# Causal 16-head attention on one core: four heads at a time in 32-row and 32-column tiles, divided after the value product

### Which function is being tuned?

```
def _L2_attn_ref(x, norm_w, Wq, bq, Wk, bk, Wv, bv, Wo, bo):
    xn = x * rsqrt(mean(x * x) + EPS) * norm_w
    q = (xn @ Wq.T + bq) in 16 heads of 8;  k and v likewise
    scores = q @ k.T / sqrt(8), -inf above the diagonal
    out = softmax(scores) @ v, heads side by side
    return xn + out @ Wo.T + bo
x = x + _L2_attn_ref(_layernorm(x), ...)
```

### Which lines change?

Heads go in four groups of four. Group j holds heads j, j+4, j+8 and j+12: head 4r+j uses 8 of the 32 rows of row group r. Only 4 masked copies of the query are made (`qm`), and a score product reads 32 rows of them, one product per row group, each into its own bank S[r]. The four score banks are not doubled. VectorE's new operation reads a score bank, adds the mask, multiplies by -SCALE, writes the probabilities' tile and keeps the row minimum; ScalarE exponentiates in place, without row sums. Value products have 32 weight columns each and write 32 rows of O; beside each runs one with a constant of ones that gives the sum of the probabilities in the other half of O, and VectorE divides once a batch. The 12 transposes of a group go in three fills of a bank: two ahead of the value products of the group before, one after the batch's projections. The bias of v is folded into the output bias, which GpSimd adds to X; GpSimd also norms the tokens.

```diff
-        q16 = [st.sb(f"q16{y}", [P, H, N]) for y in Y]
-        vm = [st.sb(f"vm{y}", [P, TPB, H * SHIFT]) for y in Y]
+        qm = [st.sb(f"qm{y}", [P, J, N]) for y in Y]
+        vm = [st.sb(f"vm{y}", [P, TPB, J * SHIFT]) for y in Y]
...
+        S = [st.ps(f"S{r}", [P, 512]) for r in range(GROUPS)]
+        T = [st.ps(f"T{s}", [P, 512]) for s in range(2)]
...
             @block.vector
+                def shift(grp):
+                    b, j, y = grp
+                    dve.wait_ge(s_ready, count(grp))
...
+                    for r in range(GROUPS):
+                        for u, part in ((0, slice(0, P)), (1, slice(P, 3 * P))):
+                            causal = mask[:, 2 * P:] if u == 0 else mask[:, P:]
+                            last = nc.vector.tensor_tensor_reduce(prob[j][:, r, part], S[r][:, part], causal, -SCALE, BIG,
+                                                                  ALU.add, ALU.min, bias[j][:, r, u:u + 1])
+                    last.then_inc(shifted, 1)
+                def save(grp, f):
+                    dve.wait_ge(fill_ready[f], count(grp))
+                    nc.vector.tensor_copy(fill_of(probT[grp[1] % 2], f), T[f % 2][:, :]).then_inc(fill_saved[f], 1)
+                def divide(b):
+                    dve.wait_ge(pv_done, (b + 1) * J)
+                    nc.vector.reciprocal(den_inv[:, :], O[:, N:2 * N]).then_inc(inverted, 1)
+                    dve.wait_ge(inverted, b + 1)
+                    nc.vector.tensor_tensor(oT[:, :], O[:, 0:N], den_inv[:, :], ALU.mult).then_inc(oT_saved, 1)
...
+                    now, _, earlier, oldest = at
+                    if now is not None:
+                        shift(now)
+                    if earlier is not None:
+                        save(earlier, 1)
+                        save(earlier, 2)
+                    if oldest is not None and oldest[1] == J - 1:
+                        divide(oldest[0])
+                    if now is not None and now[1] == J - 1 and not first:
+                        add_out(now[0] - 1)
             @block.tensor
+                def scores(grp, before):
+                    b, j, y = grp
+                    if j == 0:
+                        pe.wait_ge(qm_ready, b + 1)
+                    if before is not None:
+                        pe.wait_ge(shifted, count(before))
+                    for u in range(TPB):
+                        for r in range(GROUPS):
+                            rows = slice(RG * r, RG * (r + 1))
+                            o = S[r][:, 0:P] if u == 0 else S[r][:, P:3 * P]
+                            last = nc.tensor.matmul(o, qm[y][rows, j, u * P:(u + 1) * P], kT[y][rows, 0:(u + 1) * P],
+                                                    start=True, stop=True)
                     last.then_inc(s_ready, 1)
...
+                def weigh(grp, first):
+                    b, j, y = grp
+                    t = probT[j % 2]
+                    if j == 0:
+                        pe.wait_ge(v_saved, b + 1)
+                        if not first:
+                            pe.wait_ge(oT_saved, b)
+                        nc.tensor.matmul(O[:, :], blank[:, 0:P], blank[:, :], start=True, stop=False)
+                    for u in range(TPB):
+                        for r in range(GROUPS):
...
+                            nc.tensor.matmul(O[rows, u * P:N], vm[y][:, u, j * P + RG * r:j * P + RG * (r + 1)], p,
+                                             start=False, stop=False)
+                        for r in range(GROUPS):
...
+                            last = nc.tensor.matmul(O[rows, N + u * P:2 * N], g.c("quarter_cols")[:, RG * j:RG * (j + 1)], p,
+                                                    start=False, stop=(j == J - 1 and u == 1))
...
+                    if now is not None:
+                        scores(now, before)
+                    if earlier is not None:
+                        turn_waits(earlier)
+                        turn(earlier, 0)
+                        turn(earlier, 1)
+                    if oldest is not None:
...
+                        weigh(oldest, isinstance(oldest[0], int) and oldest[0] == 0)
...
+                    if earlier is not None:
+                        pe.wait_ge(fill_saved[0], count(earlier))
+                        turn(earlier, 2)
             @block.scalar
+                def exps(grp, rows):
...
+                            last = nc.scalar.activation(prob[j][:, r, part], prob[j][:, r, part], ACT.Exp, scale=-1.0,
+                                                        bias=bias[j][:, r, u:u + 1])
+                def save(grp):
+                    act.wait_ge(fill_ready[0], count(grp))
+                    nc.scalar.copy(fill_of(probT[grp[1] % 2], 0), T[0][:, :]).then_inc(fill_saved[0], 1)
...
             @block.gpsimd
+                def norm_tokens(b):
+                    nc.gpsimd.tensor_tensor(x0[:, :, :], batch_of(b), spread(g.mean, b), ALU.subtract).then_inc(x0_step, 1)
...
+                    nc.gpsimd.tensor_tensor(x0[:, :, :], x0[:, :, :], spread(scale, b), ALU.mult).then_inc(x0_step, 1)
...
+                    nc.gpsimd.tensor_tensor(xn[:, :, :], x0[:, :, :], every_token(w[:, cols["norm"]]), ALU.mult).then_inc(xn_ready, 1)
+                    nc.gpsimd.tensor_tensor(batch_of(b), batch_of(b), every_token(bo_all[:, :]), ALU.add).then_inc(x0_step, 1)
...
+                    nc.gpsimd.tensor_tensor(batch_of(b), batch_of(b), xn[:, :, :], ALU.add).then_inc(xn_added, 1)
                 def queries(b, y):
+                    pool.wait_ge(q_saved, b + 1)
                     pool.wait_ge(qk_saved, b + 1)
+                    nc.gpsimd.tensor_tensor(qm[y][:, :, :], qT[:, :].unsqueeze(1).broadcast_to([P, J, N]),
+                                            g.c("quarter").unsqueeze(2).broadcast_to([P, J, N]), ALU.mult).then_inc(qm_ready, 1)
...
                 with pool.Fori(0, BATCH // 2 - 1) as it:
                     queries(it * 2 + 1, 1)
+                    norm_tokens(it * 2 + 2)
```

More of the change, by code:

```diff
@@ L2377, in step @@
+                def step(at, first, last):
+                    now, _, earlier, oldest = at
                     if now is not None:
                         shift(now)
-                def between(b, i, y, first, last):
-                    if i == 1 and not last:
-                        norm_tokens(b + 1)
-                    if i == 3 and not first:
-                        add_out(b - 1)
-                run(dve, start, step, between)
+                    if earlier is not None:
[5 more added lines that the diff above has]
+                        add_out(now[0] - 1)
@@ L2387, in _ @@
+                run(dve, start, step)
                 add_out(BATCH - 1)
@@ L2480, in between @@
-                def between(b, i, y, first, last):
-                    if i == 2 and not first:
-                        project_out(b - 1)
-                    if i == 3 and not last:
-                        if not first:
-                            pe.wait_ge(out_added, b)
-                        turn_tokens(b + 1)
-                    if i == 4 and not last:
-                        project_qk(b + 1)
-                    if i == 5 and not last:
-                        project_v(b + 1)
-                run(pe, start, step, between)
+                        turn_waits(earlier)
@@ L2533, in start, with step @@
                     save_qk(0, 0)
-                    act.wait_ge(cast, 4)
+                    act.wait_ge(set_up, 5)
                     save_v(0, 0)
-                def step(now, before, earlier):
+                def step(at, first, last):
+                    now, before, earlier, oldest = at
+                    if now is not None and not last:
+                        b, j, y = now
+                        if j == 1:
+                            save_tokens(b + 1)
+                        if j == 2:
+                            save_qk(b + 1, 1 - y)
+                        if j == 3:
+                            if not first:
+                                act.wait_ge(pv_done, b * J)
+                            save_v(b + 1, 1 - y)
@@ L2538, in step @@
                     if before is not None:
[L2539 removed]
+                        exps(before, (0, 1))
                     if earlier is not None:
                         save(earlier)
[L2543 to L2551 removed]
@@ L2553, in _, with batch_of, spread, every_token @@
-                run(act, start, step, between)
-                save_out(BATCH - 1)
+                    if before is not None:
+                        exps(before, (2, 3))
+                run(act, start, step)
             @block.gpsimd
             def _(pool):
+                def batch_of(b):
+                    return g.X[:, bass.ds(b * TPB, TPB), :]
+                def spread(a, b):
+                    return a[:, bass.ds(b * TPB, TPB)].unsqueeze(2).broadcast_to([P, TPB, D])
+                def every_token(a):
```

(1 more changed line is left out.)

286 lines of the change are left out of this document (122 added, 164 removed).

### Where does the old version spend its time?

How to read it: one execution, slowest core, us unless ns; L and a number is a source line. 1 busy time by engine, 2 the same in 40 slices (tenths; PEclk the granted TensorE clock), 3 DMA queues, 4 the chain that set the end, 5 groups by cost and what they waited for, 6 DMA issues and landing times. The chain is left out here.

```text
span 8359.4 us, 129902 instructions
## 1 busy us (share of the span) xinstructions
PE 7119.4 (85%) x45388; PEld 5240.2 (63%) x45388; DVE 4621.3 (55%) x13501; ACT 2557.3 (31%) x5805; POOL 1408.2 (17%) x1383
## 2 busy tenths in 40 slices
PE   6769969999999999999999988998799789700289
PEld 3548857777777777777777766874588644300154
DVE  7666645555555555555555545665666651389730
ACT  2323323333333333333333322332354322300132
POOL 0001112222222222222222220110111100001100
PEclk8779979999999999999999988999899899855599
DMA  0000010000000000000000000000000000100000
GB/s 19 3 30 15 15 63 0 0 0 0 0 0 0 0 0 0 0 0 0 0 0 0 0 21 17 15 20 0 3 0 0 10 14 0 35 36 1 20 14 10
DMA packets 24079, 75.61 MB, mean 9 GB/s; under 512 B 1816, under 2 KB 15912, under 8 KB 21808
## 3 DMA queue, kind: packets, MB, share of 16 engines
q1 hardware_dynamic: 23984, 74.54, 2.5%
HBM read 63.00 MB, written 11.53 MB: 9 GB/s over the span
## 5 line engine op out<-in xcount | busy, mean ns | idle before, releaser
L1474 PEld LDWEIGHTS l1a_m_bank<-l1a_m_W,l1a_m_Y 128*128 128x128 f32 (+1 forms) x6144 | 731.2, 183 | 329.0 <-DVE l1a_m_W L1835 218.3
L1835 DVE TENSOR_TENSOR l1a_m_W<-l1a_m_bank,const 128x256 f32<-128x256 f32 x768 | 326.1, 425 | 1059.6 <-PE l1a_m_bank L1464 1059.6
L1637 ACT COPY l1a_m_Y<-l1a_m_bank 128x512 f32<-128x512 f32 x768 | 449.9, 586 | 1211.9 <-PE l1a_m_bank L1454 1194.1
L1464 PEld LDWEIGHTS l1a_m_bank<-l1a_m_X,l1a_m_NT 128*128 128x128 f32 (+1 forms) x6144 | 693.6, 183 | 112.2 <-issue 111.2
L1474 PE MATMUL l1a_m_bank<-l1a_m_W,l1a_m_Y 128*128 128x64 f32 (+1 forms) x6144 | 743.2, 264 | 11.4 <-DVE l1a_m_W L1835 1.9
L1464 PE MATMUL l1a_m_bank<-l1a_m_X,l1a_m_NT 128*128 128x64 f32 (+1 forms) x6144 | 741.1, 264 | 0.8 <-ACT l1a_m_X L1633 0.8
L1842 DVE TENSOR_TENSOR l1a_m_X<-l1a_m_X,l1a_m_bank 128x256 f32<-128x256 f32 (+1 forms) x768 | 324.0, 422 | 522.8 <-PE l1a_m_bank L1474 514.3
L1406 PE MATMUL l1a_m_bank<-l1a_folded,l1a_m_xpad 128*128 (+1 forms) x1024 | 556.9, 626 | 0.7 <-ACT l1a_m_fade L1625 0.7
L1396 PE MATMUL l1a_m_bank<-l1a_folded,l1a_m_xpad 128*128 (+1 forms) x1024 | 516.8, 607 | 6.3 <-POOL l1a_m_xpad L1702 2.2
L3028 PE MATMUL l3a_h_mix<-l3a_w,l3a_h_oT 128*128 128x128 f32 x64 | 16.5, 440 | 573.9 <-DMA l3a_h_oT<-l3a_o 564.8
L1454 PEld LDWEIGHTS l1a_m_bank<-const,l1a_m_X 128*128 128x128 f32 x3072 | 356.5, 141 | 219.3 <-DVE l1a_m_X L1842 193.2
(11 more groups left out here) (498 smaller groups left out, 15880.0 us busy)
## 6 DMA issues: line engine op xcount, KB each, us to landing
l1f_a_places<-l1f_place SPq DMA_DIRECT2D x32, 512.0 KB, 3.5
l1f_w<-in_w_l1f SPq DMA_DIRECT2D x2, 4172.0 KB
l3a_qkv<-l3a_a_qkv SPq DMA_DIRECT2D x16, 384.0 KB, 2.6
l3a_s_qkv<-l3a_qkv SPq DMA_DIRECT2D x3, 2048.0 KB
l3f_w<-in_w_l3f SPq DMA_DIRECT2D x2, 2888.0 KB
l2f_w<-in_w_l2f SPq DMA_DIRECT2D x2, 1928.0 KB
l1a_w<-in_w_l1a SPq DMA_DIRECT2D x1, 2080.5 KB
l1a_p_raw<-in_w_l1a_qkv SPq DMA_DIRECT2D x1, 2048.0 KB
```

The costliest lines, as they stand in the source:

```text
L1464: last = nc.tensor.matmul(bank[u][0][live(k), hh * HALF:(hh + 1) * HALF], NT[u][:, hh, live(k)], left(X[u][:, hh, :], k), start=True, stop ...
L1474: last = nc.tensor.matmul(bank[u][1][live(k), hh * HALF:(hh + 1) * HALF], Y[u][:, hh, live(k)], W[u][:, hh, :], start=True, stop=True)
L1637: nc.scalar.copy(flat(Y[u]), bank[u][2][:, :]).then_inc(Y_saved[u], 1)
L1835: nc.vector.tensor_tensor(W[u][:, :, :], bank[u][0][:, 0:HG * HALF].rearrange("p (h t) -> p h t", h=HG), g.c("level")[:, k * HALF:(k + 1) ...
```

### What were the times without the change?

| | |
|---|---|
| median of three executions | 8355.94 us (8339.14 to 8360.43) |
| profiled execution, first to last instruction | 8359.4 us |
| own time of the profiled execution | not listed apart from its span |
| PE busy | 7119.4 us, 85% |
| DVE busy | 4621.3 us, 55% |
| ACT busy | 2557.3 us, 31% |
| POOL busy | 1408.2 us, 17% |
| mean granted TensorE clock | 0.915 of 2.4 GHz |
| the changed stage, statistics included | 5908.7 to 6573.5 us |

### What was predicted before the run?

TensorE was taken as the bound. Four steps of 4.63, 2.35 once a batch and 1.1 of waiting gave 22.0 us a batch; 16 batches with start and tail, 376 us against 640.3, so 8092 us, range 8050 to 8185.

### Faster or slower?

New time over old: 0.9641, so faster.

The changed kernel takes 8054.5 us (median of four runs, 8046.8 to 8060.0), the kernel before 8358.2 beside it (8339.1 to 8360.5): a ratio of 0.9641, 95% interval 0.9626 to 0.9656, some 300 us less. The forecast was 8092 us, range 8050 to 8185: on the right side and in the range, but 38 us too slow, and close to the rival "no floor" (8051).

The account below looks back on a forecast made before the run.

Parts of the forecast that it names:

- no floor: Rival on TensorE's records: 128-column ones take 0.027 us, step 3.99, batch 19.4, total 8051 us; chance 0.12.
- scores of a step, with a switch: TensorE's 16 score records for four heads at 0.053 us, 0.85, plus 0.2 for a change of tile shape.
- values of a step, with a switch: TensorE's 32 value and denominator records at 0.053 us, 1.70, plus 0.2 for a change of tile shape.
- transposes of a step, with two switches: TensorE's 12 transposes at 0.107 us, 1.28 as before, plus two changes of tile shape at 0.2 each.
- step: TensorE's work for four heads: scores 0.85, values 1.70, transposes 1.28, four switches 0.80; sum 4.63 us.
- once a batch: TensorE's two transposes 0.21, projections 0.87, 0.43 and 0.43, bank-clearing blank product 0.21 and a switch 0.2: 2.35 us.
- divide wait: Next value products wait for VectorE's division until 3.2 instead of 2.1 us: 1.1 us a batch.
- a floor of 0.053 us a record: TensorE: each matrix instruction in the trace costs at least 0.053 us, however few columns it moves.
- Switches: TensorE's changes of tile shape, taken at 0.2 us each, four a step, 0.80 us.
- VectorE: VectorE after the change: four steps of 4.1 plus 2.6 us, 19.1 a batch, under TensorE's 20.9.
- TensorE is the bound: Kernel before: TensorE limits the attention stage, busy 564 of the batches' 612 us.
- 4.7 us of "waits": Kernel before: the part of a 38.2 us batch beyond TensorE's 33.5 us of work, put down to waits.

Follow-up runs that it names:

- The two one-tile runs: Changed kernel with all score products on one row group, 8189.2 us, or each step's value and denominator products in one group of 32 output columns, 8275.1 us.
- The runs with short scores: Changed kernel with score products moving 32 columns in three steps of four, 8055.0 us; the second also with 64 weight columns instead of 128, 8052.7 us.
- the two parts of the change that were tried alone: Kernel before without bias and mask products, 8328.3 us; kernel before with GpSimd's two 2048-column query products made in the first batch alone, 8333.7 us.
- the waits ahead of short scores: Changed kernel with 32 moving and 64 weight columns in three steps of four, TensorE's three waits moved ahead of the scores: 8090.5 us.
- more switches: Changed kernel with the second four transposes of a step between the halves of the value products, six shape changes instead of four: 8074.3 us, ratio 0.9662.

### Why was the prediction right, and where it was off?

| term of the sum | forecast us | measured us |
|---|---|---|
| scores of a step, with a switch | 1.05 | 0.90 |
| values of a step, with a switch | 1.90 | 1.44 |
| transposes of a step, with two switches | 1.68 | 1.53 |
| step | 4.63 | 3.87 |
| once a batch (what is left of a batch) | 2.35 | 2.8 |
| divide wait | 1.1 | 1.10 |
| batch | 22.0 | 19.35 |
| end of the statistics to the first scores | 11.3 | 11.5 |
| tail | 13.5 | 13.0 |

- **The mechanism** was right: thin tiles on disjoint partitions work beside each other, by the full four, in rows as in columns. The two one-tile runs show it.
- **The step that failed** is "So I see a floor of 0.053 us a record". It came from one row, sixteen records of 64 rows with 65 moving columns, and I read the missing factor as a price of records. The runs with short scores show what sets the shortest record with four tiles: the load of the weights, 0.107 us for 128 columns, shared by the tiles beside each other, so 0.027. Shared by two it gives the 0.053 of that row, where a pair of records starts every 0.105 to 0.112 us; this fits, but no run varied the two-tile case. The term was mis-sized by 16 x (0.053 - 0.027) / 2 = 0.21 us in the scores and twice that in the values, 0.64 a step, 41 us in all: nearly the whole miss. The rival "no floor" had the right number for the streams (scores 0.64, values 1.28) and was given 0.12; that its batch of 19.4 also agrees is in part luck, since it had 3.99 for the step of 3.87 and 2.35 for the 2.8 once a batch. Read as a price of weights, that row would have put no floor under the value products at all, whose weights have 32 columns.
- **Switches** cost 0.14 to 0.17, not 0.20: four in a step took 0.67 us (3.87 less 0.64, 1.28 and 1.28). But once a batch I forgot that projections behind the values carry one: query and key take 0.97 for 0.87, the value projection 0.55 for 0.43; about +0.4 with the others.
- **The divide wait** came out as worked out, 1.1 us a batch, and is on the path: 18.19 for 19.35 without it. Its two ends both came earlier than forecast: the division began 5.1 us into its step instead of 5.9, and that step took 4.4 us instead of 5.1.
- **VectorE** was forecast at 19.1 us a batch and is busy for 16.7. The shift takes the low bound, 2.2 us for eight (0.34 and 0.21 each, as the reduction from PSUM); the 0.09 for each accumulator read, carried over from ScalarE, does not exist. Reciprocal 1.75 for 1.8, product 0.42. At the true TensorE step VectorE does not bind; the rival "no floor" had feared that it would.
- **ScalarE** takes 15.0 us a batch for 12: four exponentials 1.49 us, a copy 0.58. Hidden. GpSimd's 5.2 are the 5 to 6 of the forecast.
- **"TensorE is the bound"** was half of the truth about the kernel before. The new time was worked out from record costs and not from the old time, so the error cost nothing here; had I priced the removed bias and mask products against the old time, I would have booked 92 us where the run alone gave 33 (20 in the stage). The 4.7 us of "waits" a batch were the sign: a ring of 4.14 us a pair ran beside TensorE's 3.65.
- **Not seen**: VectorE's copy of the last transposes needs the cover of the next scores. It costs 0.03 us a step here, and would have eaten any further gain in the scores. The granted clock was 1.00 but for the start (0.50) and the first batch (0.63).
- Against the median, 8054.5 - 8092 = -38: -44 from the stage (332 us for 376 from the end of the statistics to the end of the tail) and +7 from the rest of the program.

### What carries over to other kernels?

By these runs, cost a small product by two lengths, its moving columns and its weight columns, each divided by the tiles that work beside it, and take a floor out of a row only after asking which of the two that row shows. Before a removed operation is booked as gain, look for a ring through other engines of nearly the same length (a wait that appears in every round is its sign): here the two parts of the change that were tried alone gave 33 and 27 us of some 300, and the change also cuts the ring at its division. Where a PSUM bank is filled twice in a step, lay the longest other work behind the copy that frees it.

### What did the runs show of the hardware that was not expected?

- Weights set the shortest record: sixteen records of 32 moving columns, four tiles side by side, last 0.65 us with 128 weight columns and 0.43 with 64; groups of four start every 0.112 and 0.059 us.
- VectorE's accumulator read (0.08 us, L2341) lies within the next operation, while ScalarE's takes its place in the queue.
- The granted clock fell for a stretch in the middle of several runs: with all scores on one row group (0.94 over most batches, some +1.5 us), in every other batch with the waits ahead of short scores (0.93, +1.4), in one batch of each other run with short scores and three with more switches (0.92, +1.4 to +1.8). With all values in one column group, where TensorE had the most work, it stayed 1.00. What sets it off was not tested and stays open.
- Stages of unchanged code took between 7669 and 7701 us in the profiled executions; a change worth 20 us is read from its stage, not from one total.
